# A macaron block on one core: the output projections of batch 0 moved out of the attention loop

## The diff under test

The output projections of batch 0 leave the loop. `outproj_group` now serves all four groups. Before its first hidden layer, TensorE makes groups 0 and 1 of the projections (banks 4 and 5), the transposes of token group 0, group 2 of the projections (bank 4 again, behind a wait for residual 0), the transposes of token group 1, a wait for residual 1, and the logits; group 3 follows behind the first hidden layer as before. Residual and statistics of groups 0 and 1 are made by VectorE at the beginning of the second expert stage, in the form that groups 2 and 3 had.

```diff
         def back_bank(n, g):
-            return 4 if n.k == 2 else (4, 6, 0, 1)[g]
+            return (4, 5, 4, 4)[g] if n.k == 2 else (4, 6, 0, 1)[g]
...
             def first():
-                forward_pe(pe, n, 0)
-                forward_pe(pe, n, 1)
                 if outproj:
+                    outproj(0)
+                    outproj(1)
+                    forward_pe(pe, n, 0)
+                    pe.wait_ge(n.res, 1)
                     outproj(2)
+                    forward_pe(pe, n, 1)
+                    pe.wait_ge(n.res, 2)
+                else:
+                    forward_pe(pe, n, 0)
+                    forward_pe(pe, n, 1)
                 logits_pe(pe, F, 0)
                 logits_pe(pe, F, 1)
                 hidden(0, 0)
                 if outproj:
-                    pe.wait_ge(n.res, 1)
+                    pe.wait_ge(n.res, 3)
                     outproj(3)
...
                 else:
+                    residual_dve(dve, n, 0)
+                    statistics_dve(dve, n, 0)
                     scaled_dve(dve, n, 0)
+                    residual_dve(dve, n, 1)
+                    statistics_dve(dve, n, 1)
+                    low_dve(dve, n, 0)
                     scaled_dve(dve, n, 1)
-                    low_dve(dve, n, 0)
-                    low_dve(dve, n, 1)
                     residual_dve(dve, n, 2)
                     statistics_dve(dve, n, 2)
+                    low_dve(dve, n, 1)
                     front(0, 0)
...
-                if half == 1 and m == 0 and k >= NP:
-                    pe.wait_ge(s_res, k - NP + 1)
...
                 products(t, 0)
-                k, m = divmod(t, MT)
-                if m == 0 and k >= NP:
-
-                    pe.wait_ge(s_o[0], k)
-                    pe.wait_ge(s_o[1], k)
-                    outproj(0, k - NP, bank(7)[:, 0:D]).then_inc(s_op, 1)
                 products(t, 1)
-            pe.wait_ge(s_o[0], PAIRS)
-            pe.wait_ge(s_o[1], PAIRS)

             def outproj_group(g):
+                b, j = divmod(g * TPG, MT)
+                if g == 0:
+                    pe.wait_ge(s_o[0], NP)
+                    pe.wait_ge(s_o[1], NP)
+                if g == 2:
+                    pe.wait_ge(s_o[0], PAIRS)
+                    pe.wait_ge(s_o[1], PAIRS)
                 for tt in range(TPG):
-                    last = outproj(1, (g - 2) * TPG + tt, bank(back_bank(norms[2], g))[:, tt * D:(tt + 1) * D])
+                    last = outproj(b, j + tt, bank(back_bank(norms[2], g))[:, tt * D:(tt + 1) * D])
                 last.then_inc(norms[2].back, 1)
...
-                    if k >= NP - 1 and u == 2 * first_step(k + 1) + 6:
-                        residual(k - NP + 1)
-            statistics_dve(dve, norms[2], 0)
             inverses(STEPS - 1)
-            statistics_dve(dve, norms[2], 1)
             first_half(PAIRS - 1)
```

More of the change, by code:

```diff
@@ L171, in residual_dve @@
         def residual_dve(dve, n, g):
-            dve.wait_ge(n.back, g - 1 if n.k == 2 else g + 1)
+            dve.wait_ge(n.back, g + 1)
             xg = xt[:, g * TPG:(g + 1) * TPG, :]
@@ L207, in statistics_dve @@
                 dve.wait_ge(s_x[g], 16)
-            elif n.k == 2 and g < 2:
-                dve.wait_ge(s_res, TPG * (g + 1))
             else:
-                dve.wait_ge(n.res, g - 1 if n.k == 2 else g + 1)
+                dve.wait_ge(n.res, g + 1)
             for t in range(g * TPG, (g + 1) * TPG):
@@ L379, in first @@
                 if outproj:
-                    pe.wait_ge(n.res, 2)
+                    pe.wait_ge(n.res, 4)
                 output(0, 0)
@@ L724, in macaron_kernel @@
         s_o = [sem(f"s_o{half}") for half in range(2)]
-        s_op = sem("s_op")
-        s_res = sem("s_res")
         V_BANKS = (4, 5, 0, 1)
@@ L976, in first_half @@
                 nc.vector.tensor_copy(oT[b][:, p, 0:512], bank(6)).then_inc(s_o[0], 1)
-            def residual(j):
-                dve.wait_ge(s_op, j + 1)
-                nc.vector.tensor_tensor(xt[:, j, :], xt[:, j, :], bank(7)[:, 0:D], ALU.add).then_inc(s_res, 1)
             for u in range(HEADS):
```

## What the kernel has to compute

```
x = x + 0.5 * ffn(layernorm(x))      # 8 experts, top 2 per token, exact gelu
x = x + attn(layernorm(x))           # 2 batches, 1024 tokens, D = 128, 16 heads
x = x + 0.5 * ffn(layernorm(x))

attn:  sim = q . k ; attn = softmax(sim * scale) over the queries' axis n
       o[n, h, v] = sum_m attn[n, h, m] * v[m, h, v]        # 64 values a head
       out[n, d]  = sum_{h, v} o[n, h, v] * output_proj[d, h, v]
```

## Where the time went without the edit

| | before |
|---|---|
| time of the profiled execution | 831.21 us |
| its span | 829.4 us |
| median of three runs | 831.8 us |
| TensorE busy | 782.1 us (94%) |
| VectorE busy | 672.9 us (81%) |
| ScalarE busy | 623.5 us (75%) |
| GpSimd busy | 182.1 us (22%) |
| attention loop, about | 270 to 613 us of the span |

### Its profile

How to read it: one execution, slowest core, us unless ns; L and a number is a source line. 1 busy time by engine, 2 the same in 40 slices (tenths; PEclk the granted TensorE clock), 3 DMA queues, 4 the chain that set the end, 5 groups by cost and what they waited for, 6 DMA issues and landing times.

```text
span 829.4 us, 11972 instructions
## 1 busy us (share of the span) xinstructions
PE 782.1 (94%) x3618; PEld 468.8 (57%) x3618; DVE 672.9 (81%) x1344; ACT 623.5 (75%) x1025; POOL 182.1 (22%) x247
## 2 busy tenths in 40 slices
PE   5979999999796999999999999999999879999997
PEld 4658888888583233333333333333359668888885
DVE  5757888879835899999999888888866678888886
ACT  4847777776376899999998888888855657776763
POOL 3102533333300111111111111211122013333333
PEclk9989999999998999999999999999999999999999
DMA  5041212110159222221232111222000040212111
GB/s 169 1 155 51 102 51 101 51 51 1 51 194 260 51 55 52 52 51 52 77 77 52 34 47 30 44 52 51 1 2 1 21 158 33 98 51 101 51 51 51
DMA packets 28486, 54.67 MB, mean 66 GB/s; under 512 B 8336, under 2 KB 13840, under 8 KB 26384
## 3 DMA queue, kind: packets, MB, share of 16 engines
q1 hardware_dynamic: 28432, 54.01, 22.2%
HBM read 44.42 MB, written 9.57 MB: 65 GB/s over the span
## 4 chain that ended last, share of the span: by engine, by line
PE 85%; DVE 6%; DMA 3%; ACT 2%; issue 1%; SPq 1%; POOL 1%; POOLq 0%; DVEq 0%; ACTq 0%
PE ps L864 28%; PE ps L850 10%; PE ps L350 7%; PE ps L352 7%; PE ps L351 7%; PE ps L361 6%; PE ps L362 6%; PE ps L363 6%; PE ps L871 4%; DVE hlo L595 2%; DMA gb<-gates 1%; PE ps L332 1%; DVE hhi L591 1%; DVE xn L226 1%; PE ps L188 1%
## 5 line engine op out<-in xcount | busy, mean ns | idle before, releaser
L962 DVE TENSOR_SCALAR_CACHE_REDUCE ef<-ps 128x1024 f32<-128x1024 f32 x256 | 308.5, 1215 | 26.7 <-PE ps L850 19.2
L921 ACT ACTIVATE ef<-ef,nmax 128x1024 f32<-128x1024 f32 x256 | 294.0, 1149 | 29.5 <-DVE ef L962 21.8
L864 PE MATMUL ps<-ef,vs 128*64 128x512 f32 x1024 | 251.2, 609 | 3.9 <-DVE xt L980 3.8
L428 ACT ACTIVATE ps<-ps,b_sb 128x512 f32<-128x512 f32 x256 | 168.9, 662 | 104.5 <-PE ps L352 102.5
L595 DVE TENSOR_TENSOR hlo<-ps,hhi 128x512 fp32r<-128x512 f32 x256 | 165.5, 686 | 4.6 <-ACT ps L428 0.5
L864 PEld LDWEIGHTS ps<-ef,vs 128*64 128x64 f32 x1024 | 62.4, 136 | 121.8 <-issue 111.0
L591 DVE CAST hhi<-ps 128x512 fp32r<-128x512 f32 x128 | 87.6, 685 | 52.6 <-ACT ps L428 52.6
L1006 POOL TENSOR_TENSOR vs<-V,rsum 128x128 f32<-128x128 f32 x128 | 51.1, 399 | 333.9 <-DVE rsum L968 333.9
L350 PE MATMUL ps<-xhi,w1lo 128*128 128x512 f32 x256 | 105.2, 411 | 14.3 <-DVE hlo L595 14.2
L474 POOL TENSOR_TENSOR acc<-acc,ysc 128x512 f32<-128x512 f32 x56 | 71.9, 1286 | 189.7 <-DVE ysc L616 189.7
L351 PE MATMUL ps<-xlo,w1hi 128*128 128x512 f32 x256 | 103.1, 403 | 0.0
(11 more groups left out here) (85 smaller groups left out, 650.3 us busy)
## 6 DMA issues: line engine op xcount, KB each, us to landing
gb<-gates SPq DMA_DIRECT2D x16, 1024.0 KB, 4.7
qs<-qk_parts SPq DMA_DIRECT2D x128, 64.0 KB, 2.8
ks<-qk_parts SPq DMA_DIRECT2D x128, 64.0 KB, 3.0
w1raw<-in_w SPq DMA_DIRECT2D x16, 256.0 KB, 4.9
w2raw<-in_w SPq DMA_DIRECT2D x16, 256.0 KB, 5.3
qk_parts<-sthi SPq DMA_DIRECT2D x16, 256.0 KB, 2.6
qk_parts<-stlo SPq DMA_DIRECT2D x16, 256.0 KB, 3.3
xt<-in_x SPq DMA_DIRECT2D x4, 256.0 KB, 4.0
```

Source lines behind the costliest of these rows:

```text
L428: nc.scalar.activation(bank(mc), bank(mc), ACT.Gelu, bias=b1_sb[:, u, mc:mc + 1]).then_inc(F.gelu, 1)
L864: last = nc.tensor.matmul(bank(6 + half)[x * VD:(x + 1) * VD, :], vs[:, t % VRING, x * VD:(x + 1) * VD], ef[:, (2 * t + x) % ERING, half * ...
L921: nc.scalar.activation(ef[:, c, :], ef[:, c, :], ACT.Exp, scale=-1.0, bias=nmax[:, c:c + 1], accum_out=esum[:, c:c + 1]).then_inc(s_exp, 1)
L962: nc.vector.tensor_scalar(ef[:, c, :], bank(slot_bank(u), 2), -1.0, None, ALU.mult, ALU.min, accum_out=nmax[:, c:c + 1]).then_inc(s_max, 1)
```

## Measured

The kernel now needs 1.0% less time.

The changed kernel takes 823.57 us (median of four runs, 822.34 to 824.55), the kernel before beside it 832.11 us (830.87 to 832.67): ratio 0.9899, interval 0.9880 to 0.9917, so 8.5 us faster. The forecast was 823.3 us, 8.54 us faster; the runs of either kernel lie some 2 us apart, so agreement to a few tenths is partly chance.

A forecast was written before the change was run, and what follows sets the result against it. TensorE was taken to set the pace. Saving 21.36 us in the loop and adding 12.82 behind it gave -8.54 us, off the 831.8 us median: 823.3 us, range 821.0 to 826.0.

The forecast's parts named there:

- What bounds the loop: Attention loop, batch 0: TensorE sets the pace at 2.53 us a step, VectorE and ScalarE 2% behind.
- The saving in the loop: Eight borders of batch 1: each falls from 5.20 to 2.53 us, saving 8 x 2.67 = 21.36 us.
- The parts of one border: Border of batch 1: of 2.67 us extra, 1.79 is projection work, 0.88 the round trip and emptied pipe.
- The tail: Last products to first hidden matmul: two more projection groups, 14.30 us, less 1.48 of idle and slow starts, add 12.82.
- The small waits: Tail: TensorE's waits for residuals and the transposed group 1, about 0.1 us late at worst, taken as 0.
- The covers: Tail: token group 0's chain, 4.6 us, hides under projection group 1, 7.15 us; group 1's chain under group 2.
- (c): Tail: transposes of token group 0 wait for its uncovered chain, whole 4.6 us open, 827.9 us; chance 0.05.
- The clock behind the gates: Second expert stage, after the wait for the gates: slow stretch stays as before, 1.45 us of loss.
- the longer one: After the gates in the second stage: slow stretch as long as the first stage's, 1.4 us more, 824.7; chance 0.17.
- the lower end of the range: 821.0 us: 1.45 us less for no slow stretch after the gates and 0.8 for the spread of runs.
- (b): Borders of batch 1: the loop keeps its stalls of 2.67 us each, nothing saved, 844.6 us, slower; chance 0.03.
- (d): Tail: TensorE's clock falls during the 128-column products, each group taking 14.3 us, 844.8 us; chance 0.01.

The follow-up runs named there:

- e10: The e5 kernel with the split of the first expert weights four steps later, away from the fifth border of batch 1: 820.01 us, ratio 0.9859.
- e3: The kernel before with only four of the eight matmuls in each output projection of batch 0: 830.53 us, ratio 0.9991.
- e8: The e3 kernel with the residual addition one place earlier in VectorE's queue, in front of the last maxima: 824.64 us, ratio 0.9908.
- e4: The changed kernel with the transposes of token group 0 directly behind projection group 0, in front of projection group 1: 830.75 us, ratio 0.9988.
- a2_after: The changed kernel itself, unaltered, in five more runs: 823.97 us, ratio 0.9901.
- e1: The kernel before with the eight batch 0 projections and their residual additions left out of the loop, not computed at all: 811.91 us, ratio 0.9757.
- e2: The changed kernel with the eight batch 0 projections and their residual additions kept in the loop as well: 844.82 us, ratio 1.0152.
- e9: The e4 kernel with 20 matmuls of unread result filling TensorE's idle before the transposes of token group 0: 828.81 us, ratio 0.9966.
- e5: The changed kernel with 22 matmuls of unread result before the fourth output matmuls in both expert stages: 821.08 us, ratio 0.9868.

## Review

### Why the prediction was right, point by point

**What bounds the loop.** Right. TensorE sets 2.53 us a step; in the changed kernel it is busy 157.25 of 157.50 us of batch 1.

**The saving in the loop.** 21.36 forecast, 21.22 in the trace. The 0.14 comes from the fifth border: I left 0.18 us in for ScalarE's copy, 0.37 is there, and the other borders gave a few hundredths more. e10 shows why.

**The parts of one border.** The size was right, the reason only half. I wrote that 1.79 of the 2.67 us was work and 0.88 the round trip. By that, half of the work should have given 0.89 us a border; e3 gave 0.22 (5.20 to 4.98), and e8 another 0.67 when VectorE served it earlier, so that both together make the 0.89. Two bounds stood 0.22 us apart: the end of the projection, and VectorE's turn behind its second maximum. It had no effect on the forecast, since the change removes both. For a change that had only shortened the projection the same reading would have been wrong.

**The tail.** 12.82 forecast, 12.80 in the trace and 29.81 us from products to hidden in both kernels with that tail. The spacing of 7.15 us a group, 0.4 to 0.5 us for the transposes and 1.8 for the logits held. The small waits that I had put at nothing are nothing.

**The covers.** Right for the changed kernel: the chain of group 0 is 600.10 to 604.70, 4.60 us as I had summed, and 2.35 us to spare instead of 2.5. But the price that I gave for its loss, rival (c) at 827.9, was too small: e4 shows 830.75 for a cover fully gone. The term that I left out is the fall of the clock behind a standstill, 2.5 us in e4's trace, the very thing that I had read in rows 9 for the gates.

**The clock behind the gates.** I kept the row of this stage, 1.45 us of loss, and gave 0.17 to the longer one. (At 103.00 / 450 = 0.229 us a matmul the two losses of rows 9 are 1.48 and 2.87 us, not 1.45 and 2.8; their difference, 1.4, stands.) Both profiles of the changed kernel show a longer one, 12 slow spacings. Over the nine profiles without idle matmuls at the gates, that is 18 standstills of 4.8 to 5.5 us, there are 7 to 14 slow spacings. In the order before, changed, a2_after, e1, e2, e3, e4, e9, e8 the first stage, where nothing in the work differs, gives 14, 9, 8, 14, 8, 7, 10, 9 and 9; the second gives 7, 12, 12, 10, 10, 13, 8, 9 and 9. So in the first stage the number is a draw in every execution. The Trainium skill, "TensorE: Matmul & The Clock Gate", Part 1 (The HAM clock gate), says that the monitor runs free of the kernel and that the number of slow matmuls changes from run to run; these counts agree. In the second the numbers scatter alike, and nothing speaks for an effect of the shift; one profile of the kernel before and two of the changed one can't exclude it. The price of a longer stretch held: five more slow spacings cost 0.98 us, 0.2 each, as the two rows had given. What was mis-sized is the lower end of the range, where I took all of the loss back for no slow stretch: no drop at all gave 1.44 us in the second stage and not 2.5, since VectorE's delay covers part.

**How much was luck.** The mechanism and both terms are in the traces. That 823.57 lies 0.3 us from the forecast is partly luck: both profiles of the changed kernel drew a stretch about 1 us longer than the one I had kept, and its nine runs span 822.34 to 824.62.

**The rivals.** (b) is refuted by e1 and by every border of the changed kernel. (c) and (d) didn't occur; e4 shows that (c) would have brought a part of (d) with it.

### What to carry to other kernels

Work of an engine that sets the pace costs its own length wherever it stands; a move pays by the standstills that it ends, here 7.1 us of round trips in the loop and 1.5 us of waiting in the tail, and only as long as what it is placed in front of covers the next chain. Before a stall is charged to the work in it, look for the second bound: in which place of the other engine's queue the answer stands. And a standstill of TensorE of several microseconds is to be priced with the slowed stretch behind it; idle matmuls in a free bank are a cheap way to measure, and here to remove, that part.

### What the runs showed of the hardware

Standstills of 4.8 to 5.5 us of TensorE are followed by 7 to 14 slow spacings of mostly 0.43 us, at granted clock 0.50, in the first stage in identical code. At 0.2 us each that is up to 1.4 us a stage, as large as a good part of the 2 us by which executions of one kernel differ; that it makes up this part is argued, since only profiled executions show the spacings.

The time from the gates to the steady attention loop varies as well, ahead of anything that these kernels change. The last of the query and key matmuls starts at 258.48 in the profile before, 260.14 in e1 and 258.31 in the changed kernel; the third steady step starts at 274.03, 276.66 and 274.81. The granted clock from 268 to 270 us is 0.50 in the first and the last of these profiles and 0.56 in e1. What sets it there was not tried.

TensorE's clock had fallen to 0.50 behind 4.69 us of idle in e4. With 0.38 us of idle in front of the idle matmuls and 0.56 us behind them, in e5, it stayed at 1.00.
